# Transposes of the normalised tiles ahead of the modulation products, and one operation for both modulation columns

### What does this kernel compute?

```python
mod = (_silu(L0_c) @ L0_wmod).reshape(L0_c.shape[0], 6, 1, -1)
sa, ca, ga, sb, cb, gb = (mod[:, 0], mod[:, 1], mod[:, 2], mod[:, 3], mod[:, 4], mod[:, 5])
...
h = _layernorm(x, axis=-1) * (1 + ca) + sa
x = x + ga * _L0_attn_ref(h, L0_attn_Wq, L0_attn_bq, ...)      # 16 heads of 8, causal
...
h = _layernorm(x, axis=-1) * (1 + cb) + sb
x = x + gb * _L0_ffn_ref(h, ...)      # attention again, then 8 experts, top 2
```

### Which lines change?

TensorE's two transposes come first; the two products and the filler between them follow, and the filler of one step that stood between products and transposes (`WARM["silu"]`) is gone. GpSimd writes the row (0, 1) on each partition, and VectorE adds it to the two columns in one operation in place of two.

```diff
-WARM = {"start": 38, "shift": 3, "silu": 1, "hT0": 6, ...
+WARM = {"start": 38, "shift": 3, "hT0": 6, ...
...
+        zero_one = sb("zero_one", [P, 2])
...
             pool.memset(one[:, :], 1.0).then_inc(pool_setup, 1)
+            pool.iota(zero_one[:, :], pattern=[[1, 2]], base=0, channel_multiplier=0,
+                      allow_small_or_imprecise_dtypes=True).then_inc(zero_one_set, 1)
...
-                    act.wait_ge(mod_cols_done, 2)
+                    act.wait_ge(mod_cols_done, 1)
...
-                    dve.wait_ge(mod_cols_done, 2)
+                    dve.wait_ge(mod_cols_done, 1)
...
             dve.wait_ge(mod_cols_full, 1)
-            dve.tensor_copy(mod_cols[:, 0:1], bank[2][:, 0:1]).then_inc(mod_cols_done, 1)
-            dve.tensor_scalar(mod_cols[:, 1:2], bank[2][:, 1:2], 1.0, None, ALU.add).then_inc(mod_cols_done, 1)
+            dve.wait_ge(zero_one_set, 1)
+            dve.tensor_tensor(mod_cols[:, :], bank[2][:, 0:2], zero_one[:, :], ALU.add).then_inc(mod_cols_done, 1)
...
             keep_clock(WARM["start"])
-            pe.wait_ge(silu_done, 1)
-            pe.wait_ge(wmod_in[0], 16)
-            for m in range(2):
-                if m:
-                    keep_clock(WARM["shift"])
-                ins = pe.matmul(bank[2][:, m:m + 1], wmod[:, C * m:C * (m + 1)], silu_col[:, :], start=True, stop=True)
-            ins.then_inc(mod_cols_full, 1)
             pe.wait_ge(pool_setup, 2)
...
-            keep_clock(WARM["silu"])
             xT(0, 1)
+            pe.wait_ge(silu_done, 1)
+            pe.wait_ge(wmod_in[0], 16)
+            for m in range(2):
+                if m:
+                    keep_clock(WARM["shift"])
+                ins = pe.matmul(bank[2][:, m:m + 1], wmod[:, C * m:C * (m + 1)], silu_col[:, :], start=True, stop=True)
+            ins.then_inc(mod_cols_full, 1)
             keep_clock(WARM["hT0"])
             attention(0)
```

More of the change, by code:

```diff
@@ L30 @@
 TOPK_W = 8
-WARM = {"start": 38, "shift": 3, "silu": 1, "hT0": 6, "v": 4, "end0": 3, "wo0": 2, "x1": 36, "stats1": 13,
+WARM = {"start": 38, "shift": 3, "hT0": 6, "v": 4, "end0": 3, "wo0": 2, "x1": 36, "stats1": 13,
         "f": 19, "stats2": 1, "h1": 4, "end1": 12, "wo1": 1, "xf2": 25, "stats3": 8, "h3": 14}
@@ L249, in build @@
         silu_exp, silu_step, silu_done = sem("silu_exp"), sem("silu_step"), sem("silu_done")
+        zero_one_set = sem("zero_one_set")
         mod_cols_full, mod_cols_done, mod_full, mod_done = sem("mod_cols_full"), sem("mod_cols_done"), sem("mod_full"), sem("mod_done")
```

### What does the profiler show before the change?

How to read it: one execution, slowest core, us unless ns; L and a number is a source line. 1 busy time by engine, 2 the same in 40 slices (tenths; PEclk the granted TensorE clock), 3 DMA queues, 4 the chain that set the end, 5 groups by cost and what they waited for, 6 DMA issues and landing times.

```text
span 93.6 us, 1873 instructions; the slowest of 8 cores (92.8 to 93.6 us)
## 1 busy us (share of the span) xinstructions
PE 86.6 (92%) x675; PEld 62.2 (67%) x675; DVE 65.5 (70%) x182; ACT 53.1 (57%) x128; POOL 49.2 (53%) x61
## 2 busy tenths in 40 slices
PE   5958999999999898699998999999999999999990
PEld 1337667555756644566574666674899999999980
DVE  0449699879734594489969843355689786998871
ACT  4415454974754144445688776214498986898200
POOL 6249991444999703999999999994100000000000
PEclk9999999999999999999999999999999999999998
DMA  1788998700000060005160000000000286000001
GB/s 40 142 208 252 244 331 177 243 19 0 0 0 7 0 205 23 0 0 165 63 212 19 0 0 0 0 0 0 7 0 4 28 173 254 0 4 0 0 0 56
DMA packets 3753, 6.73 MB, mean 72 GB/s; under 512 B 792, under 2 KB 2336, under 8 KB 3744
## 3 DMA queue, kind: packets, MB, share of 16 engines
q1 hardware_dynamic: 3456, 6.51, 25.2%
q10 hardware_dynamic: 288, 0.11, 0.4%
HBM read 6.47 MB, written 0.14 MB: 71 GB/s over the span
## 4 chain that ended last, share of the span: by engine, by line
PE 71%; DVE 7%; ACT 6%; POOL 5%; DMA 5%; issue 3%; SPq 0%; DVEq 0%; POOLq 0%
PE bank L1196 12%; PE bank L865 11%; PE bank L1155 11%; PE bank L1029 5%; DMA wmod<-in_L_wmod 5%; PE bank L899 4%; PE bank L977 3%; POOL probs L385 3%; ACT probs L472 3%; PE bank L963 3%; PE bank L961 3%; DVE peak L662 3%; PE bank L924 2%; PE bank L902 2%; PE bank L1001 2%
## 5 line engine op out<-in xcount | busy, mean ns | idle before, releaser
L865 PE MATMUL bank<-warm 128*128 128x512 bf16 (+3 forms) x75 | 18.7, 369 | 1.1 <-DVE warm L574 1.1
L351 POOL TENSOR_TENSOR W_low<-W,W_high 128x1024 fp32r<-128x1024 f32 x8 | 18.9, 2358 | 0.6
L472 ACT ACTIVATE probs<-bank 128x384 f32<-128x384 f32 (+1 forms) x30 | 14.8, 542 | 7.2 <-PE bank L974 3.8
L349 POOL TENSOR_TENSOR W_high<-W,one 128x1024 fp32r<-128x1024 f32 x8 | 15.2, 1894 | 0.0
L549 ACT ACTIVATE probs<-bank,cols 128x256 f32<-128x256 f32 x32 | 12.6, 485 | 2.9 <-PE bank L1155 1.6
L865 PEld LDWEIGHTS bank<-warm 128*128 128x128 bf16 x75 | 7.5, 108 | 7.0 <-issue 1.9
L662 DVE TENSOR_REDUCE peak<-bank 128x2 fp32r<-128x512 f32 x16 | 10.4, 686 | 1.2 <-PE bank L963 1.2
L657 DVE TENSOR_REDUCE block_peak<-bank 128x3 f32<-128x384 f32 x16 | 8.2, 551 | 1.6 <-PE bank L961 1.5
L785 DVE TENSOR_TENSOR k_stack<-probs,q_stack 128x512 fp32r<-128x512 f32 x12 | 8.0, 690 | 1.7 <-ACT q_stack L561 1.3
L450 ACT ACTIVATE low_part_q<-bank,cols 128x256 fp32r<-128x256 f32 x8 | 4.5, 567 | 6.7 <-PE bank L899 6.7
L1155 PE MATMUL bank<-h_high,W_high 128*128 128x256 f32 x28 | 8.1, 289 | 0.0
(11 more groups left out here) (170 smaller groups left out, 197.2 us busy)
## 6 DMA issues: line engine op xcount, KB each, us to landing
W<-in_experts SPq DMA_DIRECT2D x8, 512.0 KB, 5.4
probs<-ew_rows SPq DMA_DIRECT2D x2, 512.0 KB, 5.6
wmod<-in_L_wmod SPq DMA_DIRECT2D x1, 256.0 KB, 6.0
rows_bc<-in_rows SPq DMA_DIRECT2D x1, 132.0 KB, 5.4
x_in<-in_x SPq DMA_DIRECT2D x1, 128.0 KB, 2.5
wmod<-in_L_wmod SPq DMA_DIRECT2D x1, 128.0 KB, 4.3
w_packed<-in_w_qk SPq DMA_DIRECT2D x1, 128.0 KB, 7.6
w_packed<-in_w_qk SPq DMA_DIRECT2D x1, 96.0 KB, 3.6
```

Of the source, the lines that this page charges most:

```text
L349: pool.tensor_tensor(W_parts[0][:, e, :], landed, one[:, 0:1].to_broadcast([P, WIDE]), ALU.mult).then_inc(w_high, 1)
L351: pool.tensor_tensor(W_parts[1][:, e, :], landed, W_parts[0][:, e, :], ALU.subtract).then_inc(w_low, 1)
L472: act.activation(p[:, 0:width], ps[:, 0:width], ACT.Exp, scale=SCALE).then_inc(cols_free, 1)
L865: pe.matmul(ps[:, 0:P * m], warm[:, :], warm[:, None, :].to_broadcast([P, m, P]), start=True, stop=True)
```

### How long did it take before?

| | |
|---|---|
| time, median of 3 runs | 95.39 us (95.36 to 96.7) |
| profiled execution: its time, span of its slowest core | 95.3 us, 93.6 us |
| spans of cores 0 to 7, us | 93.4, 92.8, 92.8, 92.8, 92.9, 93.4, 93.2, 93.6 |
| busy share of the span | PE 92%, PEld 67%, DVE 70%, ACT 57%, POOL 53% |
| chain that ended last | PE 71%, DVE 7%, ACT 6%, POOL 5%, DMA 5%, issue 3% |
| in that chain | DMA wmod<-in_L_wmod 5% |

### What happened to the run time?

New time over old: 1.004, so close to no change.

| | before | after |
|---|---|---|
| time, median of 23 runs each | 95.35 us | 95.75 us |
| ratio, 95% interval | | 1.004 (1.0028 to 1.0052) |
| profiled execution: time, span of its slowest core | 95.3, 93.6 us | 96.99, 95.3 us |
| chain that ended last, by engine | PE 71%, DVE 7%, DMA 5% | PE 72%, DVE 8%, DMA 3% |
| in that chain | DMA wmod<-in_L_wmod 5% | DMA x_in<-in_x 3% |

The change costs about 0.4 us (0.4% of 95.35).

A forecast was written before the change was run, and what follows sets the result against it. A chain of small steps (modulation columns, hT's two tiles, first projections) bounds it, not engine throughput. Core 7 falls to about 93.5 us, core 0 rises to 93.6 to 93.9; adding 0.1 us gives 95.5 us, range 95.1 to 95.9.

The forecast's parts named there:

- the products would be tied to the normalised tiles: Start of kernel: products, which could run beside normalisation before, now wait for it; on core 0 hT starts 0.24 us later.
- The case of core 0: Core 0 normalises until 5.99 us; products start near 6.05, hT near 6.94 for 6.70; 93.4 us becomes 93.6 to 93.9.
- the forecast's other side: Core 0's late start was chance, the slowest core usually waits for wmod; each such core gains 0.12 us: 95.2 us.
- The length behind the wait: On core 0, products start near 6.05 us and, with core 7's length of 0.66 us, end at 6.71.
- adding only 0.1 us to the time: Whole kernel, timed by its slowest core: 0.1 us added to the time, giving 95.5 us.
- core 7: Slowest core before, waiting 0.97 us for wmod; transposes first bring hT 0.12 us earlier, 93.6 us becoming about 93.5.
- may add 0.2 us more: Core 0's product pairs, 0.42 us against 0.28 on core 7, may delay it 0.2 us beyond the 0.24.
- dropping the second saves nothing beyond what moving the transposes gives: VectorE's column operations before hT: dropping the second saves nothing further, since the transposes ended later than it did.

### Why the direction was right and the size of one step was not

**What the change did.** TensorE runs its matmuls in the order of the program in every trace here. With the transposes first, the two modulation products, which need only the silu column and wmod, also wait until VectorE has normalised both tiles of x: on core 2 TensorE sat idle for 0.83 us, and the products started at 5.74 us where they had started at 4.92. That is the main cause of the 0.4 us (95.75 us for 95.35). The new order alone, with VectorE's two old operations, measured 1.0046 (1.0027 to 1.0066). The new order with the transposes fed by x as loaded, so that they wait for no normalisation, measured 1.0012 (0.9995 to 1.0028). The old order with the wait for the tiles added moved the mean span by 0.33 us, and by 0.45 us in a second kernel that also had a longer opening filler. The mean span is here the mean over all cores of all timed runs whose span was below 94.6 us, which leaves out cores that TensorE's lower clock held back until the first projections. A smaller part remains without the wait, 0.09 us of mean span, probably VectorE's operation, which now lies between the last product and hT; no run isolated it.

**Direction: the products would be tied to the normalised tiles.** The forecast said that this would make hT late on a core such as core 0, and the kernel slower. The kernel did get slower, and 95.75 us lies inside 95.1 to 95.9. But the shift was 0.4 us where the forecast added 0.1, so that the time fell inside is owed to the width of the range. The case of core 0 itself did not come back: before, it normalised late, until 5.99 us, and after until 5.41, with hT at 6.62. Its late start before looks like chance, as the forecast's other side had supposed. The length behind the wait was a little short: from the end of the normalisation to the end of the last product the forecast took 0.72 us (0.06 and 0.66, 5.99 to 6.71). On core 2 after it was 0.81 us (5.52 to 6.33), since the second transpose runs in that stretch too. From the start of VectorE's operation to hT it took 0.20 us and the trace has 0.25.

**The step that failed: adding only 0.1 us to the time.** The forecast compared two cores of one execution: core 7, last because wmod came late, would gain 0.12 us, and core 0 would lose 0.24 us or more and just overtake it. It treated cores of the other kinds as spare. Measured, the spans moved as a whole: for the order alone, on one chip, the mean span went from 93.17 to 93.64 us, the lowest span from 92.4 to 93.2, and the slowest core of the executions with all cores below 94.6 us from 93.55 to 93.96 on average. Before, products and normalisation ran side by side, and a core was late by whichever was late. After, they are in a row, and both delays count. So the shift of the average core was the better base for the sum than the gap between the two slowest cores of one profile: in the two profiles hT started at 6.30 us on average before and 6.74 after, core 3 left out.

The forecast also named a term that it then left out of its 0.1 us: core 0's longer pairs of products "may add 0.2 us more". Such cores were the slowest of the new order. On core 6 of the profile after, hT came 1.64 us behind the start of the transposes (5.38 to 7.02), and on core 2 1.21 (5.41 to 6.62). That is 0.43 us more, with pairs of 0.43 and 0.34 us for 0.29 and 0.28, and a span of 93.8 us for 93.3. As for the core that waits for wmod, on which the order would gain, it did not hold the maximum down: on none of the eight cores after did the products wait for wmod.

**The strongest other side.** It said that core 0's late start was chance and that the slowest core usually waits for wmod, and gave 95.2 us. The first half fits the profile after. But the gain that it forecast is ruled out by the changed kernel, at 1.0028 to 1.0052 of the old time.

**VectorE's one operation in place of two.** The forecast said that dropping the second saves nothing beyond what moving the transposes gives. In the old order it measured 1.000 (0.9987 to 1.0013), with 0.06 us less of mean span. In the new order the operation lies directly behind the products. From the end of the last product to hT it took 0.29 us with one operation (6.33 to 6.62) and 0.35 with two (6.30 to 6.65), so one operation gives 0.06 us on the chain there. The mean span was 93.60 us with one and 93.64 with two, in different series, so that a gain in the kernel's time is likely but not shown.

**The clock.** The forecast did not name it; the long pairs of core 0 were the trace of it. Adding a wait between the opening filler and the products showed how much it matters for single cores. Where TensorE stayed at the lower clock beyond 8 us, the first two projections took 1.22 and 1.06 us where they take 0.70 and 0.59, and the core ended near 95.1 us. That does not explain the 0.4 us, as the mean span that moved leaves these cores out.

### What carries over to other kernels?

It is worth checking an in-order queue against the order in which its inputs usually arrive over all cores, and not only against one late core's trace: hoisting an operation with a later input makes everything behind it wait for that input too. In a kernel timed by its slowest core, price a reorder by the mean shift over all cores, add what the slower kind of core adds, and ask whether two independent delays are turned from a maximum into a sum. Two small operations that end before another input of their reader arrives can be made one without a gain that shows in the time: in the old order it measured 1.000 (0.9987 to 1.0013).

### What did the hardware show that was not expected?

With the wait for the tiles added in the old order, TensorE sat idle from 5.30 to 5.65 us on core 3 of one execution, between opening filler and products, and ran at its lower clock (1.2 GHz) until after the first projections, then at the higher (2.4 GHz). One third of all cores (16 of 48) ended later than 94.6 us, against 15 of 187 in the kernel before on the same chip. With two more steps of filler, on another chip, it was 4 of 64, where the kernel before had 2 of 152. With the transposes put straight behind the filler, so that there was no gap, it was none of 92.

These counts suggest that the clock rose early where TensorE had been kept busy, and the Trainium skill, TensorE: Matmul & The Clock Gate, Part 1, has the same sense: "the default state is throttled, and activity releases the throttle." The five profiled cores that ended above 94.6 us agree: each had an idle stretch of 0.28 to 0.44 us behind the opening filler, with long pairs behind it. But the stretch alone does not decide. In the execution above, core 0 idled 0.33 us at the same place and ended at 93.5 us. The changed kernel waits for the same tiles, with 0.44 us idle on core 3 and 0.83 on core 2, and only 5 of its 177 cores ended late; the order alone, on the chip of the 16 of 48, had 5 of 109. Why the wait did so much more harm ahead of the products than ahead of the transposes stays open.

The mean granted clock of a core does not show any of this: it reads 1.000 for core 3 (span 95.1 us) as for core 6 (93.2 us). The two levels have to be read from the durations of equal instructions: 1.22 against 0.70 us for a pair of projections.
